# A fused attention and quantized feed-forward kernel on 8 cores: the softmax moves into one exponential per head, the weight rounding into an int8 conversion, and the queues are reordered

## The chip, the cores and the metric

The kernel runs on the eight cores of one Trainium2 chip. Every core does the same work on its own 8 of 64 batch rows, and the cores don't talk to each other. The metric is the device time of one execution in microseconds, which is that of the slowest core.

## The reference: what is computed

`x` is 64 batches of 64 tokens by 512 features. The core of it, for one batch:

```
h  = x[b] @ per-subject matrix + per-subject bias            # "cond1", 64x64
q, k, v = h @ Wq.T, h @ Wk.T, h @ Wv.T                       # 16 heads of 32
s  = q k^T / sqrt(32) + alibi + causal mask
x1 = x + (softmax(s) v) @ Wo.T
g  = x1[b] @ per-condition matrix                            # "cond2"
u  = quant8(hadamard(g)) @ ternary(w_up).T ; u = relu(u)^2   # feed-forward
out = x1 + quant8(hadamard(u)) @ ternary(w_down).T
```

`ternary(w)` divides by the mean of |w|, rounds to an integer and clips to -1..1. `quant8` scales each token by its largest absolute value to +-127, rounds and clips. `softmax` subtracts each row's maximum, exponentiates and divides by the row's sum.

## The kernel before, in words

A core's 8 batches are 4 **pairs** of 128 tokens; every function below takes the pair as its first argument (0 to 3). There are no loops around the whole: five instruction queues are written out by hand, one call under the other, and semaphores tie them together. A queue works strictly in its written order, so a call that waits holds back all that stand behind it on its engine.

- **TensorE (PE)**: `cond1`, `qk(j)` (16 groups of 12 matmuls for q and k), `v_product`, `scores`, `turn_p` (transposes the softmax weights, for heads 0 to 7 and 8 to 15), `pv`, `o_product`, `cond2`, then per pair `hadamard1`, `turn_q1`, `up`, `hadamard2`, `turn_q2`, `down`. Products of float32 values are done in three passes on a high and a low part, so the other engines split every operand (`copy_hi`/`split_lo`, `split_u`/`lo_u`, ...). `keep_clock`, `fill_c` and `fill_p` issue matmuls whose result nobody reads.
- **ScalarE (ACT)**: the copies out of PSUM (`copy_qk`, `copy_v`, `copy_pt`, `copy_o`, `copy_g`), `exp`, `w_round` (scales the raw feed-forward weights and adds 12582912, which rounds them), `w_abs_sum` for w_down, `relu`, `square`, `split_u`, `copy_upper`, and the scalings `scale_y1`, `scale_y2`.
- **VectorE (DVE)**: `add_alibi`, `row_max`, `less_max`, `exp_sum`, `exp_recip`, `clip_low` and `clip_high` for the ternary weights, and in the feed-forward `max1`, `scale1`, `round1`, `copy_q1t`, `farthest_stage`, `lo_u`, `last_stage`, `max2`, `scale2`, `round2`, `copy_q2t`, `add_out`.
- **GpSimd (POOL)**: gathers of the per-batch matrices, `less_max` for heads 8 to 15, `normalize`, and two of the Hadamard stages on `gT` (`turn_g`).
- **SyncE (SP)** issues the loads and stores.

The softmax of a pair goes through two halves r of 8 heads. In each, `row_max` gives 8 maxima per token; `less_max` subtracts them over 8 x 64 columns (on DVE for r = 0, on POOL for r = 1); `exp` is one activation over all 512 columns; `exp_sum` adds up each head's 64.

The raw w_up and w_down share two staging buffers (`late` and `hid`): w_down's two halves are loaded when `clip_low` has read the rounded w_up out of them. The same buffers then serve the feed-forward (`sq`, `out_sb` in `late`), so its first steps wait for the last weights to leave.

Once the attention of all pairs is through, the feed-forward of pair 3 is the last chain: `up(3)`, `relu`, `square`, `farthest_stage(3)`, `hadamard2(3)`, `last_stage(3)`, `max2(3)`, `scale2(3)`, `last_round2`, `last_turn_q2`, `last_down`, `last_add_out`.

## Time and profile before

| | us |
|---|---|
| three runs, median (lowest to highest) | 136.69 (136.29 to 137.38) |
| the profiled execution, its own time | 136.42 |
| span of its slowest core (core 4), first to last instruction | 134.3 |
| spans of the eight cores | 129.3 to 134.3 |
| busy in core 4's span: PE / DVE / ACT / POOL | 117.6 / 89.0 / 74.5 / 46.6 |

The span leaves out 2.1 us at the ends of the execution. All times further down are from core 4 unless another core is named, in microseconds from the first instruction of that core. TensorE has two clock levels, 2.4 and 1.2 GHz; the profile prints the granted clock as a share of full speed, so 1.00 is 2.4 GHz throughout and 0.63 is a stretch that is mostly at 1.2 GHz.

### The profile page before, as it was taken

What the parts mean: (1) busy time and instruction counts of PE and PEld (TensorE: products, weight loads), DVE (VectorE), ACT (ScalarE), POOL (GpSimd) and SP (SyncE); (2) the same over time, 40 slices, a digit from 0 to 9 for tenths busy, and PEclk for the clock granted to TensorE, in tenths of its full rate; (3) what the DMA queues carried; (4) which work ended last, traced back from release to release, by engine and by line L of the source; (5) the groups of instructions that cost most, each with busy time, mean ns of one, the idle gap of its engine ahead of it and who ended that gap; (6) DMA issues with size and microseconds to landing.
All of it is one profiled execution on the core that took longest, in us unless ns stands there. A gap on an engine that the chain in (4) does not pass through costs nothing.

```text
span 134.3 us, 3250 instructions; the slowest of 8 cores (129.3 to 134.3 us)
## 1 busy us (share of the span) xinstructions
PE 117.6 (88%) x1363; PEld 92.3 (69%) x1363; DVE 89.0 (66%) x173; ACT 74.5 (55%) x123; POOL 46.6 (35%) x46
## 2 busy tenths in 40 slices
PE   6907999999999999786999999679898969879981
PEld 2306679999999888575786797569686566637451
DVE  1125433039974639726878789894989999976972
ACT  4033338458499957594898475646932923472020
POOL 1873600005967994413838930493000000000000
PEclk9996589999999999999999999986999999999999
DMA  2987999996000188200000000000000020020102
GB/s 22 267 231 56 345 301 344 323 320 221 13 15 0 29 272 260 81 0 0 7 0 0 15 5 0 0 5 0 0 5 0 0 83 0 2 78 35 43 5 78
DMA packets 5790, 11.62 MB, mean 86 GB/s; under 512 B 656, under 2 KB 1040, under 8 KB 5776
## 3 DMA queue, kind: packets, MB, share of 16 engines
q1 hardware_dynamic: 4944, 10.10, 24.7%
q10 hardware_dynamic: 544, 1.05, 2.9%
q0 software_dynamic: 288, 0.26, 0.8%
q8 instruction: 11, 0.18, 0.5%
q14 instruction: 3, 0.02, 0.1%
HBM read 10.36 MB, written 1.05 MB: 85 GB/s over the span
## 4 chain that ended last, share of the span: by engine, by line
PE 56%; DVE 17%; DMA 13%; ACT 7%; issue 4%; POOL 1%; DVEq 0%
PE bank L403 23%; DMA hid<-downT 7%; PE bank L546 6%; PE bank L530 5%; DMA bias_rows<-bias_table,idx_sb 4%; PE bank L360 4%; PE bank L379 4%; PE bank L509 3%; DVE hid L1080 3%; PE bank L396 2%; PE bank L451 2%; DVE u L1069 2%; ACT hid_upper L800 2%; DVE up_w L978 2%; DMA idx_sb<-idx 2%
## 5 line engine op out<-in xcount | busy, mean ns | idle before, releaser
L360 PE MATMUL bank<-up_w 128*128 128x512 bf16 x47 | 11.6, 380 | 0.0
L1324 POOL TENSOR_TENSOR s<-s,srow 128x512 f32<-128x512 f32 x8 | 8.4, 1053 | 8.0 <-DVE srow L1012 8.0
L1311 POOL TENSOR_TENSOR wv_lo<-v_kd,wv_hi 128x1024 fp32r<-128x1024 f32 x2 | 4.8, 2409 | 16.0 <-ACT wv_hi L711 16.0
L530 PE MATMUL bank<-q1T,up_w 128*128 128x128 bf16 x128 | 9.0, 233 | 1.1 <-DVE q1T L1061 1.1
L1296 POOL DMA_INDIRECT w_in<-w,row_idx x8 | 9.3, 1159 | 1.8 <-issue 1.5
L281 POOL TENSOR_TENSOR gT<-gT 128x256 f32<-128x256 f32 x12 | 8.5, 731 | 2.6 <-ACT gT L770 2.3
L403 PE MATMUL bank<-h_hi,wk_hi 128*128 128x256 f32 x32 | 9.3, 291 | 0.0
L1006 DVE TENSOR_REDUCE srow<-s 128x8 f32<-128x512 f32 x8 | 5.4, 678 | 5.8 <-ACT s L748 5.7
L360 PE MATMUL bank<-y 128*128 128x512 bf16 x24 | 8.2, 511 | 1.2 <-DVE y L1146 1.2
L403 PE MATMUL bank<-h_hi,wq_hi 128*128 128x256 f32 x32 | 9.2, 288 | 0.0
L530 PEld LDWEIGHTS bank<-q1T,up_w 128*128 128x128 bf16 x128 | 8.1, 104 | 1.6 <-DVE q1T L1061 1.4
L732 ACT ACTIVATE k_bd<-bank,slot_mask 128x256 f32<-128x256 f32 x16 | 6.6, 475 | 4.3 <-PE bank L403 4.3
L403 PE MATMUL bank<-h_lo,wk_hi 128*128 128x256 f32 x32 | 9.0, 281 | 0.0
L403 PE MATMUL bank<-h_lo,wq_hi 128*128 128x256 f32 x32 | 9.0, 281 | 0.0
L403 PE MATMUL bank<-h_hi,wk_lo 128*128 128x256 f32 x32 | 9.0, 281 | 0.0
L403 PE MATMUL bank<-h_hi,wq_lo 128*128 128x256 f32 x32 | 9.0, 280 | 0.0
L546 PE MATMUL bank<-had_signs,u_hi 128*128 128x256 f32 x32 | 8.3, 297 | 0.7 <-DVE u_lo L1073 0.5
L955 DVE TENSOR_TENSOR h_lo<-bank,h_hi 128x512 fp32r<-128x512 f32 x4 | 2.8, 691 | 8.9 <-ACT h_hi L720 8.9
L284 POOL TENSOR_TENSOR s<-s,srow 128x512 f32<-128x512 f32 x4 | 4.7, 1166 | 11.4 <-DVE srow L997 11.4
L805 ACT ACTIVATE hid<-hid,sc 128x1024 f32<-128x1024 f32 (+1 forms) x4 | 4.1, 1036 | 6.9 <-DVE sc L1095 6.9
L990 DVE SCALAR_TENSOR_TENSOR s<-bank,cst_sb 128x512 f32<-128x512 f32 x8 | 5.4, 684 | 3.9 <-PE bank L451 3.9
L546 PE MATMUL bank<-had_signs,u_lo 128*128 128x256 f32 x32 | 7.8, 280 | 0.0
(135 smaller groups left out, 343.9 us busy)
## 6 DMA issues: line engine op xcount, KB each, us to landing
x_in<-x SPq DMA_DIRECT2D x4, 256.0 KB, 6.5
k_bd<-wkT ACTq DMA_DIRECT2D x2, 512.0 KB
s<-wqT SPq DMA_DIRECT2D x1, 1024.0 KB, 8.6
v_kd<-wvT SPq DMA_DIRECT2D x1, 1024.0 KB, 10.8
late<-upT SPq DMA_DIRECT2D x1, 1024.0 KB
hid<-upT SPq DMA_DIRECT2D x1, 1024.0 KB, 17.6
late<-downT SPq DMA_DIRECT2D x1, 1024.0 KB
hid<-downT SPq DMA_DIRECT2D x1, 1024.0 KB, 9.3
```

The lines of the kernel that those rows point to most:

```text
L281: eng.tensor_tensor(dv[:, :, n], sv[:, :, 0], sv[:, :, 1], op).then_inc(done, 1)
L360: pe.matmul(dst, bf[:, 0:P], bf[:, 0:512], start=True, stop=True)
L379: mm = pe.matmul(dst[f * T:f * T + T, e, m, :], rows[r, n:n + T], w[r, :], start=not on_top, stop=(m == KC - 1 or not on_top))
L403: mm = pe.matmul(dst, lhs(a, k), rhs(b, k), start=(k == 0 and n == 0), stop=(k == KC - 1 and n == 2))
L530: mm = pe.matmul(ps45[:, m * P:(m + 1) * P], up_w[:, k, m * P:(m + 1) * P], q1T[:, k, :], start=(k == 0), stop=(k == KC - 1))
L546: mm = pe.matmul(dst, piece[:, 4 * half + 2 * apart + odd, :], neighbour_signs[odd], start=(odd == 0 and piece is u_hi), stop=(odd == 1 an ...
L732: ins = act.activation(k_bd[:, 2 * group:2 * group + 2, m, h, :], src.rearrange("p (c t) -> p c t", c=2), ACT.Copy, scale=slot_mask[:, h:h ...
L990: dve.scalar_tensor_tensor(s[:, c % 2, heads(r), :].rearrange("p h k -> p (h k)"), bank[r], DH ** -0.5, alibi[:, heads(r), :].rearrange("p ...
L1006: dve.tensor_reduce(srow[:, 1, heads(r)], s[:, c % 2, heads(r), :], AX.X, ALU.add).then_inc(d_sum, 1)
L1296: pool.indirect_dma_start(dst, None, table, bass.IndirectOffsetOnAxis(ap=rows, axis=0)).then_inc(done, 16)
L1311: pool.tensor_tensor(part(w_lo["wv"], *k), staged("wv", *k), part(w_hi["wv"], *k).bitcast(F32), ALU.subtract).then_inc(p_wvlo, 1)
L1324: pool.tensor_tensor(s[:, c % 2, heads(r), :], s[:, c % 2, heads(r), :], srow[:, 2, heads(r)].unsqueeze(2).broadcast_to([P, 8, T]), ALU.mu ...
```

## The change

1. **Softmax.** `less_max` and `exp_sum` are gone, on DVE and on POOL. `row_max` writes the negated maximum, and `exp` becomes eight activations of 64 columns, one per head, with that maximum as the bias and with an accumulator output that gives the row's sum.
2. **Weight rounding.** `w_round` writes int8 instead of adding a large constant to a float, into other buffers (`u` for w_up, `wo_stage` for w_down). One `clip` on DVE, from int8 to bf16, takes the place of `clip_low` and `clip_high`. The staging buffers are free when `w_round` is done, so the loads of w_down wait for `a_fround`. Since the rounded weights now lie in `u` and `wo_stage`, some first uses of these buffers wait for `clip`.
3. **Fillers.** `fill_c(0, 2)`, `fill_p(1, 3)`, `fill_c(1, 4)` and `fill_c(2, 4)`, 13 matmuls in all, are gone. Those from `fill_c(3, 3)` on stay.
4. **Order.** All five queues but SP's are rewritten.

```diff
             def exp(c, r):
-                act.wait_ge((d_less, p_less)[r], c + 1)
-                act.activation(s[:, c % 2, heads(r), :], s[:, c % 2, heads(r), :], ACT.Exp).then_inc(a_exp, 1)
+                act.wait_ge(d_max, 2 * c + r + 1)
+                if c >= 1:
+                    act.wait_ge(d_recip, 2 * (c - 1) + r + 1)
+                for h in range(8 * r, 8 * r + 8):
+                    ins = act.activation(s[:, c % 2, h, :], s[:, c % 2, h, :], ACT.Exp, bias=srow[:, 0, h:h + 1], accum_out=srow[:, 1, h:h + 1])
+                ins.then_inc(a_exp, 1)
...
             def w_round(n, half):
                 act.wait_ge(d_ftotal, 3 * n + 3)
-                act.activation(ffn_stage(half), ffn_stage(half), ACT.Copy, bias=MAGIC, scale=wsum[:, n, 4:5]).then_inc(a_fround, 1)
+                if n == 1:
+                    act.wait_ge(p_wolo, 1)
+                act.activation(ffn_rounded(n, half), ffn_stage(half), ACT.Copy, scale=wsum[:, n, 4:5]).then_inc(a_fround, 1)
...
-            def clip_low(n, half):
+            def clip(n, half):
                 dve.wait_ge(a_fround, 2 * n + half + 1)
-                dve.tensor_scalar(ffn_half(n, half), ffn_stage(half), MAGIC, -1.0, ALU.subtract, ALU.max).then_inc(d_fclip, 1)
-
-            def clip_high(n, half):
-                dve.wait_ge(d_fclip, 2 * n + half + 1)
-                dve.tensor_scalar(ffn_half(n, half), ffn_half(n, half), 1.0, None, ALU.min).then_inc(d_fready, 1)
+                dve.tensor_scalar(ffn_half(n, half), ffn_rounded(n, half), -1.0, 1.0, ALU.max, ALU.min).then_inc(d_fready, 1)
...
-            fill_c(2, 4)
-            pv(3)
+            o_product(3)
             hadamard2(1, 0)
             hadamard2(1, 1)
-            o_product(3)
...
-            down(2)
+            down(1)
             hadamard2(3, 0)
             hadamard2(3, 1)
+            down(2)
             keep_clock(21, up_w[:, 0, :], bank[6])
```

ScalarE's queue from its first `exp` on. Before (`s<-s` is `exp`, `late` and `hid` are written by `w_round`, `pT` by `copy_pt`, `v_kd` by `copy_v`, `k_bd` and `qT` by `copy_qk`):

```order
L716 ACTIVATE wo_hi<-gT 128x512 x2
L748 ACTIVATE s<-s 128x512
L732 ACTIVATE k_bd<-bank,slot_mask 128x2x128 x4
L748 ACTIVATE s<-s 128x512
L813 ACTIVATE late<-late,wsum 128x2048
L735 ACTIVATE qT<-bank 128x256
L813 ACTIVATE hid<-hid,wsum 128x2048
L754 ACTIVATE pT<-bank 128x512
L743 ACTIVATE v_kd<-bank 64x256 x4
L754 ACTIVATE pT<-bank 128x512
```

And in the changed kernel, whose `w_round` writes `u`:

```order
L724 ACTIVATE k_bd<-bank,slot_mask 128x2x128 x2
L743 ACTIVATE s,srow<-s,srow 128x64 x8
L724 ACTIVATE k_bd<-bank,slot_mask 128x2x128 x4
L743 ACTIVATE s,srow<-s,srow 128x64 x8
L708 ACTIVATE wo_hi<-wo_stage 128x1024
L708 ACTIVATE wo_hi<-gT 128x512 x2
L750 ACTIVATE pT<-bank 128x512 x2
L724 ACTIVATE k_bd<-bank,slot_mask 128x2x128 x2
L735 ACTIVATE v_kd<-bank 64x256 x4
L727 ACTIVATE qT<-bank 128x256
L811 ACTIVATE u<-late,wsum 128x2048
```

The exponentials are eight instructions each and stand ahead of `split_wo` and `copy_pt`; both `w_round` of w_up stand behind `copy_v(0)`.

VectorE's queue between the feed-forward of pair 1 and that of pair 2 (`u<-late` is `farthest_stage`, `hid<-bank` `last_stage`, `wo_stage<-hid` `round2`, `wo_stage<-bank` `copy_q2t`, `q<-y` `round1`, `x_in` `add_x(3)`). Before:

```order
L1069 TENSOR_TENSOR u<-late 128x512 x2
L1036 TENSOR_SCALAR sc<-sc 128x1
L1038 RECIPROCAL sc<-sc 128x1
L1040 TENSOR_SCALAR sc<-sc 128x1
L1073 TENSOR_TENSOR u_lo<-u,u_hi 128x512 x2
L1016 TENSOR_TENSOR oT_lo<-bank,oT_hi 128x2x2x128
L982 TENSOR_SCALAR down_w<-down_w 128x2048 x2
L1080 TENSOR_TENSOR hid<-bank,hid_upper 128x2x256
L1055 TENSOR_SCALAR q<-y 128x512
L1080 TENSOR_TENSOR hid<-bank,hid_upper 128x2x256
L1105 TENSOR_SCALAR wo_stage<-hid 128x1024
L1020 TENSOR_TENSOR x_in<-bank,x_in 128x512
```

And in the changed kernel:

```order
L1001 TENSOR_TENSOR oT_lo<-bank,oT_hi 128x2x2x128
L976 TENSOR_SCALAR down_w<-wo_stage 128x2048
L1056 TENSOR_TENSOR u<-late 128x512 x2
L1088 TENSOR_SCALAR sc<-sc,wsum 128x1
L1060 TENSOR_TENSOR u_lo<-u,u_hi 128x512
L1016 TENSOR_REDUCE sc<-bank 128x1
L1060 TENSOR_TENSOR u_lo<-u,u_hi 128x512
```

`split_o(3)` and the last `clip` now come ahead of `farthest_stage(1)`, and no clip stands behind `lo_u`; `max1(2)` has moved from ahead of `farthest_stage(1)` to between its two `lo_u`.

TensorE's last rows. Before (`L571` is `down`, the group of 21 `keep_clock`, `L581` `last_turn_q2`, `L592` `last_down`):

```order
L558 MATMUL bank<-ident_bf,wo_stage 128x128 x8
L360 MATMUL bank<-up_w 128x512 x3
L571 MATMUL bank<-down_w,wo_stage 128x512 x8
L546 MATMUL bank<-had_signs,u_hi 128x256
```

And at the end of the changed kernel:

```order
L542 MATMUL bank<-had_signs,u_lo 128x256
L567 MATMUL bank<-down_w,wo_stage 128x512 x8
L356 MATMUL bank<-up_w 128x512 x21
L577 MATMUL bank<-ident_bf,wo_stage 128x128 x8
```

`down(2)` has moved from ahead of `hadamard2(3)` to behind it, right before the 21 fillers; on VectorE `add_out(2)` stands between `max2(3)` and `scale2(3)`.

## Rows read from the trace of the kernel before

**Rows 1.** Spans of the cores and their granted clock

```profile
core 3: 129.3 us, clock 0.970
core 4: 134.3 us, clock 0.960
```

**Rows 2.** Stretches: length, busy (count) of PE, PEld, DVE, ACT, POOL; clock, DMA share, GB/s

```profile
38.00:50.00 12.00, 12.00 (x161) 10.51 (x160) 5.95 (x9) 10.75 (x19) 9.83 (x6) 1.00 0.27 79
50.00:65.00 15.00, 12.62 (x150) 10.12 (x154) 9.50 (x17) 10.31 (x19) 5.88 (x7) 1.00 0.26 86
65.00:80.00 15.00, 15.00 (x280) 12.04 (x266) 12.90 (x26) 11.31 (x18) 9.92 (x11) 1.00 0.02 4
80.00:97.00 17.00, 14.44 (x191) 12.28 (x191) 14.27 (x35) 11.09 (x20) 6.01 (x7) 0.90 0.00 1
...
88.60:93.20 4.60, 4.56 (x42) 4.57 (x43) 2.89 (x10) 2.45 (x4) 3.34 (x4) 0.63 0.02 4
```

**Rows 3.** ScalarE in order: start us, us, line, what; its groups by shape below

```profile
57.07 1.91 ACT L809 ACTIVATE down_w<-hid 128x2048 bf16<-128x2048 f32 x1 [1.54 <-DMA hid<-downT]
58.89 0.19 ACT L809 ACTIVATION_READ_ACCUMULATOR down_w<-hid 128x1 f32 x1
58.98 0.61 ACT L748 ACTIVATE s<-s 128x512 f32<-128x512 f32 x1
66.22 2.00 ACT L813 ACTIVATE late<-late,wsum 128x2048 f32<-128x2048 f32 x1
68.11 0.62 ACT L748 ACTIVATE s<-s 128x512 f32<-128x512 f32 x1
...
L805 ACT ACTIVATE hid<-hid,sc 128x1024 f32<-128x1024 f32 x3 | 3.4, 1141 | 3.5 <-DVE sc L1095 3.5
L743 ACT ACTIVATE v_kd<-bank 64x256 f32<-64x256 f32 x16 | 6.0, 376 | 0.1
L805 ACT ACTIVATE hid<-hid,sc 128x512 f32<-128x512 f32 x1 | 0.7, 722 | 3.4 <-DVE sc L1095 3.4
L816 ACT ACTIVATE first_act<-y 128x1 f32<-128x1 f32 x1 | 0.2, 202 | 0.0
```

**Rows 4.** VectorE's first `row_max`: start us, us, line, what

```profile
35.60 0.69 DVE L997 TENSOR_REDUCE srow<-s 128x8 f32<-128x512 f32 x1
```

**Rows 5.** The chain that ended last, in order of time: start us, us, what

```profile
33.21 1.03 PE bank L451 x32
...
88.64 2.94 PE bank L530 x32
91.58 1.61 PE bank L509 x8
```

**Rows 6.** Core 3's TensorE at the same two steps

```profile
85.19 1.96 PE L530 MATMUL bank<-q1T,up_w 128*128 128x128 bf16 x32 [0.52 <-DVE q1T L1061]
86.99 1.11 PE L509 MATMUL bank<-cst_sb,gT 128*128 128x128 f32 x8
```

**Rows 7.** VectorE in the feed-forward: start us, us, line, what

```profile
93.82 1.28 DVE L1069 TENSOR_TENSOR u<-late 128x512 f32<-128x512 f32 x2
...
106.40 1.29 DVE L1069 TENSOR_TENSOR u<-late 128x512 f32<-128x512 f32 x2
119.43 1.28 DVE L1069 TENSOR_TENSOR u<-late 128x512 f32<-128x512 f32 x2
```

**Rows 8.** The end on TensorE: start us, us, line, what

```profile
123.54 4.71 PE L360 MATMUL bank<-up_w 128*128 128x512 bf16 x21
128.72 0.73 PE L581 MATMUL bank<-ident_bf,wo_stage 128*128 128x128 bf16 x8 [0.47 <-DVE wo_stage L1128]
```

**Rows 9.** Core 4's TensorE ahead of `up(1)`

```profile
87.73 0.38 PE L520 MATMUL bank<-ident_bf,q 128*128 128x128 bf16 x4 [1.47 <-DVE hid L1080]
```

**Rows 10.** VectorE's clips by shape: names, shapes, count | busy us, mean ns | idle

```profile
L978 DVE TENSOR_SCALAR up_w<-hid 128x2048 bf16<-128x2048 f32 x1 | 2.3, 2271 | 1.1 <-ACT hid L813 1.1
L982 DVE TENSOR_SCALAR down_w<-down_w 128x2048 bf16<-128x2048 bf16 x2 | 1.3, 684 | 0.0
```

More of the change, by code:

```diff
@@ L25 @@
 I32 = mybir.dt.int32
+I8 = mybir.dt.int8
 P = 128
@@ L341, in _ @@
             for half in range(2):
-                sp.wait_ge(d_fclip, half + 1)
+                sp.wait_ge(a_fround, half + 1)
                 load_ffn_weight(sp, 1, half)
@@ L666, in _ @@
             hadamard2(0, 1)
+            turn_p(3, 0)
             cond2(2)
+            turn_p(3, 1)
             turn_q1(1)
+            pv(3)
             up(1, 0)
@@ L687, in _ @@
             hadamard2(2, 0)
-            turn_q2(1)
             hadamard2(2, 1)
             fill_c(3, 5)
-            down(1)
+            turn_q2(1)
             turn_q1(3)
@@ L780, in relu @@
                 if f == 0:
[L781 removed]
+                    act.wait_ge(a_fround, 3)
                 else:
@@ L840, in _ @@
             copy_qk(8)
+            exp(0, 0)
             copy_qk(9)
+            copy_qk(10)
+            exp(0, 1)
             split_wo()
-            exp(0, 0)
-            copy_qk(10)
+            copy_pt(0, 0)
+            copy_pt(0, 1)
             copy_qk(11)
-            exp(0, 1)
+            copy_v(0)
+            copy_qk(12)
             w_round(0, 0)
-            copy_qk(12)
+            exp(1, 0)
+            copy_qk(13)
+            copy_o(0)
+            copy_qk(14)
             w_round(0, 1)
-            copy_pt(0, 0)
-            copy_v(0)
-            copy_pt(0, 1)
-            copy_o(0)
-            copy_qk(13)
+            exp(1, 1)
+            copy_v(1)
             w_abs_sum(1, 0)
-            copy_v(1)
-            copy_qk(14)
-            exp(1, 0)
+            copy_g(0)
+            copy_pt(1, 0)
+            copy_qk(15)
+            copy_pt(1, 1)
             w_abs_sum(1, 1)
-            exp(1, 1)
-            copy_qk(15)
-            copy_pt(1, 0)
-            copy_pt(1, 1)
-            copy_g(0)
             copy_v(2)
             copy_o(1)
+            exp(2, 0)
             w_round(1, 0)
-            exp(2, 0)
+            exp(2, 1)
             copy_v(3)
-            exp(2, 1)
             scale_y1(0)
-            w_round(1, 1)
-            copy_g(1)
             copy_pt(2, 0)
             copy_pt(2, 1)
-            copy_o(2)
+            copy_g(1)
+            w_round(1, 1)
             relu(0, 0)
@@ L879, in _ @@
             relu(0, 1)
+            copy_o(2)
             square(0, 1)
+            exp(3, 0)
             split_u(0, 0)
             split_u(0, 1)
+            exp(3, 1)
             scale_y1(1)
@@ L885, in _ @@
             copy_g(2)
-            exp(3, 0)
-            exp(3, 1)
+            copy_pt(3, 0)
+            copy_pt(3, 1)
+            copy_o(3)
             relu(1, 0)
@@ L891, in _ @@
             square(1, 1)
-            copy_pt(3, 0)
-            copy_pt(3, 1)
             split_u(1, 0)
             split_u(1, 1)
-            copy_o(3)
             scale_y2(0)
@@ L1066, in farthest_stage @@
                 dve.wait_ge(a_sq, 2 * f + 2)
+                if f == 0:
+                    dve.wait_ge(d_fready, 2)
                 if f >= 1:
@@ L1102, in round2 @@
                 dve.wait_ge(a_y2, f + 1)
+                if f == 0:
+                    dve.wait_ge(d_fready, 3)
                 if f >= 1:
@@ L1108, in copy_q2t @@
                 dve.wait_ge(s_q2t, f + 1)
+                if f == 0:
+                    dve.wait_ge(d_fready, 4)
                 if f >= 1:
@@ L1226, in _ @@
             last_stage(0, 1)
-            exp_sum(3, 0)
+            max2(0)
             copy_q1t(1)
-            max2(0)
-            exp_recip(3, 0)
-            exp_sum(3, 1)
-            exp_recip(3, 1)
             scale2(0)
-            back1(1)
-            back2(0)
-            max1(2)
+            split_o(3)
+            clip(1, 1)
             farthest_stage(1, 0)
             farthest_stage(1, 1)
+            back2(0)
+            lo_u(1, 0)
+            max1(2)
+            lo_u(1, 1)
             scale1(2)
-            lo_u(1, 0)
-            lo_u(1, 1)
-            split_o(3)
-            clip_high(1, 0)
-            clip_high(1, 1)
-            last_stage(1, 0)
-            round1(2)
-            last_stage(1, 1)
             round2(0)
             add_x(3)
+            round1(2)
+            last_stage(1, 0)
+            last_stage(1, 1)
+            copy_q2t(0)
             copy_q1t(2)
             max2(1)
+            turn_g(3)
             scale2(1)
-            copy_q2t(0)
-            turn_g(3)
             farthest_stage(2, 0)
@@ L1270, in _ @@
             scale2(2)
+            back1(3)
+            copy_q2t(1)
             back2(1)
-            back1(3)
-            add_out(1)
             round2(2)
-            copy_q2t(2)
             farthest_stage(3, 0)
             farthest_stage(3, 1)
+            back2(2)
             lo_u(3, 0)
             lo_u(3, 1)
-            back2(2)
-            add_out(2)
+            add_out(1)
+            copy_q2t(2)
             last_stage(3, 0)
@@ L1284, in _ @@
             max2(3)
+            add_out(2)
             scale2(3)
+            back2(3)
             last_round2()
-            back2(3)
             last_copy_q2t(1)
@@ L1351, in _ @@
             lo_wv(1)
-            gather_w2(1)
-            less_max(0, 1)
             normalize(0, 0)
```

149 lines of the change are left out of this document (60 added, 89 removed).

## The prediction

> **What bounds the kernel now.** I read the spans of the cores first [rows 1]: about one per cent of mean clock separates cores that are four to five microseconds apart in span, so the slow ones lose something at a few places and not evenly. The busy table by stretches comes second [rows 2]. Up to 80 us TensorE is full or nearly so, with one hole of 2.4 us in 50 to 65. From 80 on VectorE is: 14.27 of 17 us up to 97. ScalarE is never the bound, but look at its numbers between 38 and 97 us: 10.75, 10.31, 11.31 and 11.09, which is 43.5 of 59 us. It has 15.5 us left there, and that is where the change puts its work. Third, the chain of waits [rows 5]: in the middle it goes through `up(1)` and `hadamard1(2)`, which take 2.94 and 1.61 us on core 4, against 1.96 and 1.11 on core 3 [rows 6]; the granted clock there is 0.63, a mixture of 2.4 and 1.2 GHz [rows 2]. VectorE starts `farthest_stage(1)` at 93.82 [rows 7] because it has first waited for `hadamard1(2)`. From there to the end every stage is a hand-over between VectorE, ScalarE and TensorE.
>
> **The price of the new exponential.** Before, one call costs ScalarE 0.62 us, of which some 0.1 overlaps with the next, so 0.52 [rows 3]. Now it is eight activations of 64 columns, each with a per-partition operand and an accumulator read. No row shows such a piece, so I build it. Two activations with a per-partition operand and SBUF source take 1141 ns at 1024 columns and 722 at 512 [rows 3], which is 0.82 ns per column, and leaves 0.35 us for 64 columns. The overlap with the next: `w_round` lasts 2.00 us but the next starts after 1.89, so 0.11. The accumulator read lasts 0.19 and delays what follows by 0.09 (58.89 to 58.98). One head is 0.35 - 0.11 + 0.09 = 0.33, and a call of eight 2.65 us. The upper end is no overlap of the activations at all, as the `v_kd` copies show, which last 376 ns and follow each other at about that pace: 8 x (0.35 + 0.09) = 3.5; I do not expect it, since those copies move 64 partitions to others. The lower end is an operand that costs nothing: the 128x1 activation takes 202 ns, so 64 columns take 0.25, less 0.11, plus 0.09, times eight: 1.85. I take 2.65, since it comes from rows of the same operand kind and memory. Eight calls add 8 x (2.65 - 0.52) = 17.0 us to ScalarE, more than the 15.5 that were free. **ScalarE becomes the bound of the attention half.**
>
> The Trainium skill (VectorE: DVE Perf Modes, section on the TRN2 errata) gives ScalarE from SBUF to SBUF 224 cycles plus one per column, 240 ns for 64 columns. [...] The same section advises at least 512 columns per operation, which speaks against the split; the trace agrees, since 8 x 64 columns come to five times the price of 512.
>
> **What ScalarE's queue then does.** It starts earlier. `scores(0)` still ends at 34.24, as the same work stands ahead of it [rows 5]. VectorE no longer has the two sums of w_up (2.3 us each) in front of `add_alibi`, which with `row_max` takes 0.7 each: the first exponential can start at 35.65, where before `row_max(0, 0)` only began at 35.60 [rows 4]. From there to the end of `exp(3, 1)` I add up everything in the queue, by pace: 8 exponentials 21.2; six `k_bd` copies at 0.37, 2.2; four `qT` at 0.28, 1.1; `split_wo` 2.0; eleven 512-column copies (`copy_pt`, `copy_o`, `copy_g`) at 0.5, 5.5; sixteen `v_kd` at 0.39, 6.3; four `w_round` at 1.9, 7.6; two `w_abs_sum` at 1.91, 3.8; `scale_y1(0)` 0.6; two `relu` and two `square` 2.2; two `split_u` 1.1. That is 53.6, so `exp(3, 1)` ends at 89.3 if ScalarE is never idle. I followed the other queues to see whether it is: the only wait I find is about 0.3 us for the scale of w_up. So 89.5. Behind it stand `scale_y1(1)` and `copy_upper(0)` (0.6 each, 90.7), then `last_stage(0)` (1.3), `max2(0)` (1.15) and `copy_q1t(1)` (0.4) on VectorE, and `up(1, 0)` starts at 93.6 against 88.64, **5.0 us late**.
>
> **What is given back.** (a) The late `up(1)` finds less in its way. Before, `farthest_stage(1)` had to wait for `hadamard1(2)` behind a slow `up(1)`; now it waits for its own squares only, 3.5 us after the start of `up(1, 0)` (0.95 for the half, then relu and square twice on ScalarE): 97.1 against 93.82 [rows 7], 3.3 late. (b) From `farthest_stage(1)` to the end of `copy_q1t(2)` VectorE took 8.4 us. Now it has 7.5: the clips of w_down (two at 0.64 in pace, [rows 10]) and `split_o(3)` (0.6) are gone from there, `back2(0)` (0.2), a `scale1` that was hidden and `copy_q2t(0)` (0.6) have come in. 2.4 late. (c) `copy_q2t(0)` is then missing ahead of `farthest_stage(2)`: 107.9 against 106.40, 1.5 late. (d) Up to `farthest_stage(3)` VectorE loses `copy_q2t(1)` and `add_out(1)` from the crowded part, 0.65 on the path each time it counts, a little more by better packing: 120.1 against 119.43, 0.65 late. From there to `last_stage(3)` nothing changes.
>
> **The tail costs again.** Before, `down(2)` stood ahead of `hadamard2(3)`, in a wait of TensorE. Now it is 8 matmuls of 512 columns behind it, 1.75 us, and the 21 fillers (4.71 us, pace 4.55, [rows 8]) follow: `last_turn_q2` cannot start before 6.3 us after `hadamard2(3)`, where before it started 5.0 after (128.72 less 123.7). VectorE needs 5.0 + 0.65 (`add_out(2)`) + 0.15 (`back2(3)`) = 5.8, so the fillers are last: 1.3 us more. If they weren't, 0.8 would remain.
>
> **Parts at nothing.** The saved DVE time of the attention half (four `less_max` and eight `exp_sum`) is idle time there, because the sums now end when ScalarE's exponential ends. POOL's four `less_max` likewise. The clip from int8 may take 0.7 to 2.3 us, by the clips of the trace in their fastest and slowest form [rows 10]; at each of its four places ScalarE is in an exponential meanwhile, so it is hidden up to 2.4 us. The load of w_down comes free about 5 us later, at 49.3, but ScalarE wants it only at 58.5, where before it waited for it, 1.54 us for the second half alone [rows 3]; this gain is inside the sum of the queue. The new waits on `clip` (`d_fready`) and on `w_round` are met by VectorE's order. The 13 fillers were 0.2 us each in TensorE's waits: no time by themselves.
>
> **Sum.** 0.65 + 1.3 = 1.95 us on a span of 134.3: 136.3. With the 2.1 us around the span that is 138.4, against 136.42 of this execution and 136.69 in the median. I forecast **138.4**, 1.2% slower. About 1% is what a measurement of this kernel can tell from no change.
>
> **Rivals.**
> - *The exponentials are cheaper than built.* In a saturated queue all eight counts move `exp(3, 1)`, and I find the end moving with it nearly one to one. At 1.85 us a call it ends 6.4 us sooner; then the bound goes back to TensorE and VectorE, and only some 4 of them can be kept, since `up(1, 0)` would be 1.4 early and core 3 shows that the later part gains no more than its clock dip: 134.4, faster. For it: five of the six terms of a head are fixed costs that might overlap. Against: the rows with the same operand. At 2.3 us a call the two effects cancel: 136.4, no change. This is the middle case.
> - *TensorE slows while it waits.* ScalarE as the bound leaves holes on TensorE: by my count about 2.6 us at 71.5 (`turn_p(2, 1)` behind `exp(2, 1)`), where fillers stood, 2.4 us ahead of `hadamard2(0)` (behind `exp(3, 0)` and `split_u(0)`), and 1.8 in pieces from there to `up(1)`. On core 4 before, holes of 1.47 and 0.5 us came right before the stretch at 0.63 [rows 5, 9]. If the fall comes at `up(1)`, where the path is, it costs what cores 3 and 4 differ in there, 1.0 + 0.5, and about 0.3 more in `o_product(3)` behind it: 138.4 + 1.8 = 140.2. The Trainium skill (TensorE: Matmul & The Clock Gate, part on the HAM clock gate) has the throttled level as the default that activity releases, which would make removed fillers a cost of this kind; the trace shows such a fall on half of the cores, with the fillers in place.
> - *No part shows up*, since ScalarE's new work falls into its waits. The counts speak against it: 17.0 into 15.5. Its time would be that of the tail alone, less the dip of 1.5: 136.5, in the middle case too.
>
> **Chances.** Forecast 0.37 (137.3 to 139.6, from calls of 2.5 to 2.8 us), middle case 0.22, clock fall 0.24, cheap exponentials 0.17. The range takes in the middle, most of the clock case and the edge of the cheap one: 134.8 to 140.6. Of the forecast a fifth lies within 1% of the time before. Faster 0.18, same 0.29, slower 0.53.
>
> **What the profile will show.** Right: 64-column exponentials of about 0.33 us in pace, with ScalarE over 95% busy from 36 to 89 us; `exp(3, 1)` ending near 89.5; `up(1)` near 93.6; VectorE with waits for ScalarE in the attention half; the fillers running into `last_turn_q2` with no wait between. It would be wrong if a call takes under 2.4 us, if ScalarE has idle time from 36 to 89, if the end isn't decided by pair 3's chain behind `up(1)`, or if the granted clock falls at another place than before.

## The result: 4.1% slower, over three times what was forecast

| | us |
|---|---|
| after, median of 10 runs (lowest to highest) | 143.17 (142.10 to 146.76) |
| before, median of 10 runs beside them | 137.33 (136.29 to 137.99) |
| after / before | 1.041 (95%: 1.036 to 1.046) |
| forecast, and its range | 138.4 (134.8 to 140.6) |
| the profiled execution of after: time, span of its slowest core | 142.9, 141.1 |

The direction was right, and the time lies outside the range. The ratios here and below leave out the runs in which one die showed a lower clock than the other or the whole was over 1.5% above the fastest, while medians and ranges count every run, so the two can differ, and where no ratio stands, too few runs were left for one.

### The profile page after: what moved, and what is told of

It is laid out like the page before. It is cut to its first block, busy times and chain, and to the rows that moved or that the text cites. A ratio compares the mean times of both kernels' runs of the same rounds, so it can differ in the third digit from the quotient of the medians.

```text
span 141.1 us, 3343 instructions; the slowest of 8 cores (137.3 to 141.1 us)
## 1 busy us (share of the span) xinstructions
PE 119.0 (84%) x1350; PEld 94.3 (67%) x1350; DVE 77.7 (55%) x157; ACT 89.6 (64%) x243; POOL 38.5 (27%) x42
## 4 chain that ended last, share of the span: by engine, by line
PE 35%; ACT 32%; DVE 13%; issue 12%; DMA 6%; POOL 1%; DVEq 0%; ACTq 0%
ACT s L743 14%; PE bank L399 11%; PE bank L356 5%; PE bank L526 5%; DMA bias_rows<-bias_table,idx_sb 5%; PE bank L447 3%; ACT late L780 3%; ACT v_kd L735 2%; PE bank L392 2%; DVE hid L1069 2%; PE bank L375 2%; ACT late L784 2%; PE bank L542 2%; DVE u L1056 2%; ACT down_w L805 1%
## 5 line engine op out<-in xcount | busy, mean ns | idle before, releaser
L743 ACT ACTIVATE s<-s,srow 128x64 f32<-128x64 f32 x64 | 21.3, 336 | 1.6 <-DVE srow L991 1.6
L1299 POOL TENSOR_TENSOR s<-s,srow 128x512 f32<-128x512 f32 x8 | 8.7, 1085 | 32.3 <-DVE srow L997 32.3
L743 ACT ACTIVATION_READ_ACCUMULATOR s<-s,srow 128x1 f32 x64 | 12.1, 190 | 0.0
L526 PE MATMUL bank<-q1T,up_w 128*128 128x128 bf16 x128 | 10.2, 253 | 2.0 <-DVE q1T L1046 2.0
L526 PEld LDWEIGHTS bank<-q1T,up_w 128*128 128x128 bf16 x128 | 9.5, 117 | 2.8 <-DVE q1T L1046 2.5
L456 PE MATMUL bank<-cst_sb,s 128*128 128x128 f32 x32 | 4.9, 279 | 5.5 <-POOL s L1299 5.5
L780 ACT ACTIVATE late<-bank 128x512 f32<-128x512 f32 x8 | 4.6, 589 | 5.7 <-PE bank L526 5.7
L356 PE MATMUL bank<-up_w 128*128 128x512 bf16 x34 | 8.2, 379 | 0.0
L1275 POOL DMA_INDIRECT w_in<-w,row_idx x8 | 7.7, 962 | 1.7 <-issue 1.2
## 6 DMA issues: line engine op xcount, KB each, us to landing
v_kd<-wvT SPq DMA_DIRECT2D x1, 1024.0 KB, 10.8
```

The source lines that it names most:

```text
L356: pe.matmul(dst, bf[:, 0:P], bf[:, 0:512], start=True, stop=True)
L456: mm = pe.transpose(bank[r][:, m * P:(m + 1) * P], s[:, c % 2, j:j + 2, :].rearrange("p h k -> p (h k)"), ident)
L526: mm = pe.matmul(ps45[:, m * P:(m + 1) * P], up_w[:, k, m * P:(m + 1) * P], q1T[:, k, :], start=(k == 0), stop=(k == KC - 1))
L743: ins = act.activation(s[:, c % 2, h, :], s[:, c % 2, h, :], ACT.Exp, bias=srow[:, 0, h:h + 1], accum_out=srow[:, 1, h:h + 1])
L780: act.activation(half_blocks(sq, half), bank[4 + half], ACT.Relu).then_inc(a_relu, 1)
L1275: pool.indirect_dma_start(dst, None, table, bass.IndirectOffsetOnAxis(ap=rows, axis=0)).then_inc(done, 16)
```

## The profile after

All times are from core 7, the slowest. The cores [rows 1]:

```profile
core 4: 137.3 us, clock 0.963
...
core 7: 141.1 us, clock 0.939
```

The same four stretches as in [rows 2], with the same columns:

```profile
38.00:50.00 12.00, 9.95 (x85) 8.74 (x84) 7.52 (x10) 10.69 (x37) 7.86 (x6) 0.86 0.00 0
50.00:65.00 15.00, 14.50 (x169) 11.94 (x167) 5.79 (x9) 14.92 (x48) 4.24 (x5) 1.00 0.46 145
65.00:80.00 15.00, 11.65 (x188) 9.47 (x191) 7.55 (x18) 14.88 (x50) 3.95 (x6) 0.98 0.02 3
80.00:97.00 17.00, 14.20 (x269) 11.85 (x263) 12.26 (x27) 13.91 (x46) 7.92 (x11) 0.90 0.01 2
```

ScalarE, the fourth busy column, is full from 50 to 80 us (29.8 of 30), and TensorE, which was full before between 65 and 80, has 11.65 of 15. The bound has moved as forecast. But two things are not as forecast: ScalarE has 10.69 of 12 us in the first stretch, and from 36 to 89 us it is busy for 49.94 of 53, 94% where over 95% was forecast; and TensorE's clock is 0.86 in the first stretch, where it was 1.00.

ScalarE's groups of the exponential, with the count, busy us and mean ns, and the instructions that read out the row sums; then VectorE's two groups of clips [rows 10]:

```profile
L743 ACT ACTIVATE s<-s,srow 128x64 f32<-128x64 f32 x64 | 21.3, 336 | 1.6 <-DVE srow L991 1.6
L743 ACT ACTIVATION_READ_ACCUMULATOR s<-s,srow 128x1 f32 x64 | 12.1, 190 | 0.0
L976 DVE TENSOR_SCALAR down_w<-wo_stage 128x2048 bf16<-128x2048 int8 x2 | 2.4, 1222 | 0.0
L976 DVE TENSOR_SCALAR up_w<-u 128x2048 bf16<-128x2048 int8 x2 | 2.4, 1221 | 1.5 <-ACT u L811 1.5
```

ScalarE in order of time: the start of the first exponential, the only two waits of over 0.2 us that the view shows up to the last one, and the last exponential itself:

```profile
35.81 0.35 ACT L743 ACTIVATE s<-s,srow 128x64 f32<-128x64 f32 x1 [1.64 <-DVE srow L991]
36.16 0.33 ACT L743 ACTIVATE s<-s,srow 128x64 f32<-128x64 f32 x1
...
49.43 2.00 ACT L811 ACTIVATE u<-late,wsum 128x2048 int8<-128x2048 f32 x1 [1.25 <-DVE wsum L972]
...
83.13 0.60 ACT L780 ACTIVATE late<-bank 128x512 f32<-128x512 f32 x1 [1.51 <-PE bank L526]
...
91.84 0.33 ACT L743 ACTIVATE s<-s,srow 128x64 f32<-128x64 f32 x1
```

The first wait is for the scale of w_up, which needs `w_total(0)` behind `scores(1)`; the second is `relu(0, 0)` waiting for `up(0, 0)`. TensorE at those places and at `up(1)` [rows 5, 6] shows why both are late:

```profile
44.08 0.66 PE L456 MATMUL bank<-cst_sb,s 128*128 128x128 f32 x4 [2.05 <-POOL s L1299]
46.58 1.99 PE L447 MATMUL bank<-k_bd,qT 64*64 64x128 f32 x32
...
77.53 0.65 PE L456 MATMUL bank<-cst_sb,s 128*128 128x128 f32 x4 [2.97 <-POOL s L1299]
...
79.39 1.92 PE L447 MATMUL bank<-k_bd,qT 64*64 64x128 f32 x32 [0.21 <-ACT pT L750]
81.24 2.75 PE L526 MATMUL bank<-q1T,up_w 128*128 128x128 bf16 x32
...
96.75 3.44 PE L526 MATMUL bank<-q1T,up_w 128*128 128x128 bf16 x31 [0.32 <-DVE q1T L1046]
```

In the middle of `turn_p(0)` and of `turn_p(2)`, TensorE waits 2.05 and 2.97 us (below, such a wait is a **hole**), each time for `normalize`, which waits for ScalarE's exponentials. The work behind the hole then runs slowly: `scores` takes 1.99 and 1.92 us, where the same 32 matmuls took 1.03 before [rows 5], and `up` 2.75 and 3.44, where it can take 1.96 [rows 6].

The other cores show that the slow work is what ScalarE then waits for. On cores 0 to 2 the hole in `turn_p(0)` is 1.75 to 1.86 us long and the clock stays at 1.00 behind it; `scores(1)` takes 1.10 us, and ScalarE does not wait for the scale of w_up. On cores 3 to 7 it is 1.88 to 2.07 us long, the clock falls, and ScalarE waits 1.14 to 1.29 us; from the first to the last exponential these cores need 55.6 to 56.0 us, cores 0 to 2 only 54.6 to 54.7. The hole in `turn_p(2)` (2.94 to 2.97 us) is followed by a fall on all eight cores. Core 0:

```profile
44.28 0.65 PE L456 MATMUL bank<-cst_sb,s 128*128 128x128 f32 x4 [1.86 <-POOL s L1299]
...
46.29 1.10 PE L447 MATMUL bank<-k_bd,qT 64*64 64x128 f32 x32
```

The end on VectorE and TensorE [rows 7, 8]:

```profile
101.57 1.29 DVE L1056 TENSOR_TENSOR u<-late 128x512 f32<-128x512 f32 x2 [2.58 <-ACT late L784]
...
112.67 1.29 DVE L1056 TENSOR_TENSOR u<-late 128x512 f32<-128x512 f32 x2 [0.45 <-ACT late L784]
125.15 1.29 DVE L1056 TENSOR_TENSOR u<-late 128x512 f32<-128x512 f32 x2 [1.31 <-ACT late L784]
```

```profile
129.29 1.90 PE L567 MATMUL bank<-down_w,wo_stage 128*128 128x512 bf16 x8
131.03 4.70 PE L356 MATMUL bank<-up_w 128*128 128x512 bf16 x21
135.56 0.61 PE L577 MATMUL bank<-ident_bf,wo_stage 128*128 128x128 bf16 x8
```

`down(2)`, the fillers and `last_turn_q2` follow each other with no wait.

## The experiments

Two theories. **A**: ScalarE's 17 us are the bound, and the holes that ScalarE makes on TensorE let its clock fall, which sends the work back to ScalarE late. **B**: the new order, the late sums of w_up and the tail are at fault. In the expectations, "before" is the kernel before and a "fall" is one of the granted clock.

**A yardstick.** In every kernel, the first exponential starts at a different time on each core (33.7 to 36.6 us in the changed kernel), since the clock falls at start-up for longer or shorter; in the profiled runs of both kernels, cores 0 to 3 are also at 0.81 from 28 to 36 us. This scatter is as large as what is looked for. So I read from each profile three pieces per core: the start of the first exponential, from there to the start of the last exponential instruction (I), and from there to the end (II). Where the queues have another order, other work lies ahead of that last instruction, so between the old and the new order only I + II compares. Ranges are over the eight cores.

| kernel | I | II | I + II | time, median | before beside it |
|---|---|---|---|---|---|
| before | 46.1 to 48.7 | 45.4 to 47.1 | 91.5 to 95.8 | 137.33 | |
| after | 54.6 to 56.0 | 47.9 to 49.4 | 103.6 to 105.3 | 143.17 | 137.33 |
| after + 34 fillers | 53.0 to 53.1 | 47.9 to 48.1 | 101.0 to 101.2 | 141.59 | 136.39 |
| after + the 13 old fillers | 56.7 to 58.7 | 47.9 to 48.1 | 104.7 to 106.7 | 144.09 | 136.18 |
| after, one exponential per call | 43.1 to 44.4 | 49.2 to 49.6 | 92.3 to 93.7 | 132.41 | 137.08 |
| after, half of the calls in eight | 46.6 to 47.6 | 47.8 to 49.3 | 94.4 to 96.8 | 133.94 | 137.08 |
| after, softmax of before | 46.0 to 46.2 | 50.1 to 51.3 | 96.1 to 97.3 | 137.20 | 137.08 |
| before + softmax part | 67.0 to 70.8 | 43.2 to 43.4 | 110.2 to 114.0 | 155.07 | 136.39 |
| before + int8 + half softmax | 54.8 to 58.4 | 43.3 to 44.7 | 98.4 to 103.1 | 143.09 | 136.18 |
| before without its 13 fillers | 45.4 to 48.5 | 45.4 to 47.0 | 91.4 to 95.5 | 136.57 | 136.18 |
| before + int8 part | 45.9 to 46.8 | 45.4 to 47.1 | 91.3 to 93.3 | 133.94 | 136.39 |

### Fill the holes

```diff
             turn_p(0, 0)
+            keep_clock(9, kept, bank[6])
             turn_p(0, 1)
...
             turn_p(2, 0)
+            keep_clock(13, up_w[:, 0, :], bank[6])
             turn_p(2, 1)
...
+            keep_clock(6, up_w[:, 0, :], bank[6])
             hadamard2(0, 0)
...
+            keep_clock(3, up_w[:, 0, :], bank[6])
             cond2(2)
...
+            fill_c(2, 3)
             turn_q1(1)
```

> The changed kernel with 34 fillers put into the five holes that its trace shows on TensorE (9 inside turn_p(0), 13 inside turn_p(2), 6 ahead of hadamard2(0), 3 ahead of cond2(2), 3 ahead of turn_q1(1)), nothing else changed. Theory A (ScalarE's 17 us of exponentials are the bound, and the 3 us beyond my sum are TensorE at 1.2 GHz after holes that ScalarE makes): the granted clock stays at 1.00 from 40 to 104 us and the time falls by 2 to 3.5 us, to 139.7 to 141.2. Theory B (the new order is at fault: late sums of w_up and the tail; the clock is a by-product): within 1 us of 143.2.

Measured: 141.59, 1.038 (1.029 to 1.046) of before; theory A's 139.7 to 141.2 is missed by 0.4. The clock of the kernel with fillers, core 7, over the stretches of the three falls (columns as above):

```profile
44.00:50.00 6.00, 5.57 (x122) 4.79 (x122) 4.42 (x8) 5.94 (x19) 4.02 (x4) 1.00 0.06 11
...
76.00:84.00 8.00, 7.47 (x148) 6.48 (x148) 5.72 (x11) 7.97 (x25) 2.85 (x4) 1.00 0.01 3
...
92.00:97.00 5.00, 5.00 (x50) 4.59 (x51) 3.72 (x9) 3.66 (x7) 2.40 (x3) 1.00 0.04 10
```

and of the changed kernel, core 7:

```profile
44.00:50.00 6.00, 5.92 (x59) 5.37 (x60) 3.27 (x6) 4.69 (x12) 5.79 (x5) 0.72 0.00 0
...
76.00:84.00 8.00, 6.26 (x113) 5.41 (x121) 4.25 (x10) 6.40 (x13) 3.86 (x5) 0.79 0.02 3
...
96.00:101.00 5.00, 4.68 (x76) 4.52 (x70) 2.92 (x7) 2.52 (x5) 1.79 (x3) 0.66 0.03 10
```

0.72, 0.79 and 0.66 became 1.00, and so it is on all eight cores from 40 to 104 us. ScalarE now has 5.94 of 6 and 7.97 of 8 us, and the yardstick falls by 2.5 to 4.3 us to the same 101.0 to 101.2 on all eight cores. The time fell less, because the slowest core had lost its time elsewhere:

```profile
core 6: 139.8 us, clock 0.951
core 7: 135.0 us, clock 0.986
```

Core 6 starts its first exponential at 38.8 us and core 7 at 34.0; from there both take 101.0. On core 1 the first exponential starts at 35.4, near the forecast's 35.65, and its span is 136.4, where the forecast had 136.3.

### Put the old fillers back, and take them out of the kernel before

```diff
+            fill_c(0, 2)
             pv(1)
...
+            fill_p(1, 3)
             turn_p(2, 0)
...
+            fill_c(1, 4)
             scores(3)
...
+            fill_c(2, 4)
             turn_q1(1)
```

> The changed kernel with the 13 fillers it dropped put back, each group behind the nearest step of the new order: two ahead of pv(1), three ahead of turn_p(2, 0), four ahead of scores(3), four ahead of turn_q1(1). The yardstick is the time from the first exponential to the end on each core, 103.6 to 105.3 us in the changed kernel and 101.0 on every core with 34 fillers inside the holes. If the missing fillers let the clock fall, it comes down to about 101 to 102. If the holes are new and lie elsewhere (inside turn_p, behind the exponentials), it stays at 103 to 105.5 and the clock falls at 79 us as in the changed kernel; only the fall near 97 may go.

Measured: 144.09, 1.065 (1.058 to 1.072). II lost its fall at `up(1)`, with four fillers ahead of `turn_q1(1)`; I became 57 to 59 us, and core 7 shows the fall behind the hole of `turn_p(2)`:

```profile
76.00:84.00 8.00, 6.42 (x86) 4.25 (x87) 2.10 (x6) 5.02 (x8) 3.74 (x5) 0.66 0.00 1
```

The four fillers ahead of `scores(3)` now stand behind that hole: they run at 1.2 GHz for 1.89 us, and `relu(0, 0)`, which needs `up(0, 0)` behind them, waits 3.82 us instead of 1.51. Three of the four groups do not lie in the new holes.

The other direction removes the four calls from the kernel before.

> The kernel before without its 13 fillers, nothing else. From the first exponential to the end it has 91.5 us on cores without a fall of the clock and 93.6 to 95.8 on the others. If these fillers kept the clock in the old order, further falls show between 50 and 90 us and the slowest core loses 1 to 3 us. If not, the yardstick stays at 91.5 to 95.8 and the time within 1%.

Measured: 136.57 against 136.18, and a yardstick of 91.4 to 95.5, as before. The missing fillers are not the cause at the first two falls; these holes are new, and lie where ScalarE's exponentials end late. At `up(1)` the four put back did keep the clock, which is worth the 1.4 us of piece II.

### Take ScalarE's work away

```diff
-                for h in range(8 * r, 8 * r + 8):
-                    ins = act.activation(s[:, c % 2, h, :], s[:, c % 2, h, :], ACT.Exp, bias=srow[:, 0, h:h + 1], accum_out=srow[:, 1, h:h + 1])
+                ins = act.activation(s[:, c % 2, heads(r), :], s[:, c % 2, heads(r), :], ACT.Exp)
```

> The changed kernel with all its orders, but each exponential is one activation of 512 columns again; the subtraction of the maxima and the row sums are left out (the sums are set to 1), so ScalarE's 17 us are gone and nothing comes back to VectorE or GpSimd. Theory A (ScalarE's queue is the bound, with TensorE at 1.2 GHz behind the holes it makes): the end comes 9 us or more before that of the changed kernel, 134 or less, and TensorE doesn't fall between 40 and 80 us. Theory B (the new order, the late sums of w_up and the tail cost the time): it stays within 3 us of the changed kernel, 140 or more.

The second kernel does this for r = 0 only. Where the exponential is a single call, both kernels leave out the subtraction of the maxima and the row sums (the sums are set to 1), so nothing of it goes back to VectorE.

> As the kernel with one exponential per call, but only for heads 0 to 7; heads 8 to 15 keep eight activations (again the subtraction and the sums of heads 0 to 7 are left out). 8.5 of ScalarE's 17 us are gone. If ScalarE is saturated throughout, the gain is about linear in the time taken from it: half of what the kernel with one exponential per call gains. If the bound goes over to TensorE and VectorE when only part is removed, it has most of that gain already: within 1.5 us of it.

Measured: 132.41 and 133.94, against 137.08 of before. Taking 8.5 us from ScalarE takes some 9 off the yardstick (104.1 to 95.4, means of the eight cores), the other 8.5 only 2.4 (93.0). So the cost is not linear: it sets in where ScalarE's queue becomes longer than the other engines' work. Both measure what ScalarE's time costs in the new order, and not a version that could be used.

### One part alone in the old order

> The kernel before, its order and its fillers kept, with the softmax part of the change alone: less_max and exp_sum gone, eight exponentials of 64 columns. Theory A: ScalarE gets 17.0 us more where 15.5 are free, so it is slower by 3 to 6 us, 140 to 143, without the new order. Theory B: the exponentials go into ScalarE's waits, within 1.5 us of the kernel before.

Measured: 155.07, 1.140 (1.128 to 1.152). Theory A had 140 to 143, so it was right in the direction and far off in the size. VectorE's largest wait on core 4, in us, times and longest:

```profile
DVE srow L1005 <- ACT s L748: 21.1, 7, 4.3
```

Against 9.2 us in the changed kernel. The yardstick is 111.6 in the mean, where the changed kernel has 104.1, and the time is 12 us longer. Int8 rounding alone takes 1.4 off the yardstick and up to 2.5 off the time (the next run), so the new order is worth 6 and some 10 us to the split exponentials. Theory B, by which the order holds the loss, is false for this softmax.

> The kernel before, its order kept, with the int8 rounding alone (one clip in the place of clip_low, none in that of clip_high, w_down loaded when w_round is done). VectorE loses about 5 us of clips and the load of w_down starts about 1.2 to 2.3 us sooner, which ScalarE waits for on the slow cores. Theory A: faster by 1 to 2.5 us, since this part costs ScalarE nothing. Theory B has it neutral as well, within 1 us, since there it isn't among the causes.

Measured: 133.94, 0.984 (0.975 to 0.994). With more runs below it was 0.995 (0.987 to 1.002), so a gain of half a per cent to one and a half, not clear of none.

### The new order with the old softmax, and half and half

> The changed kernel with int8 rounding, its orders and its fillers, but the softmax of the kernel before: maxima subtracted on VectorE and GpSimd, one exponential of 512 columns, sums on VectorE, each placed right behind row_max and right ahead of exp_recip. Nothing is left out of the computation. Theory A: ScalarE's queue is free again, so it ends near the kernel with int8 alone in the old order, 132 to 136. Theory B: the order itself costs, so it stays at 139 or more.

Measured: 137.20 against 137.08. Between the two theories: the order costs nothing against the time before, but it does not hold the gain of int8 rounding either. With the same softmax and int8 rounding, the yardstick is 96.5 in the new order and 92.2 in the old (means of the eight cores), all of it in piece II, and the first exponential starts 1.1 us sooner. So the new order costs some 3 us with the old softmax and gives some 10 with the split one. Which of its moves costs them is not shown. The split softmax itself is then worth the rest, 137.20 to 143.17, some 6 us in the new order.

The hybrid keeps eight exponentials for heads 8 to 15 and gives heads 0 to 7 their old softmax:

```diff
             def exp(c, r):
+                if r == 0:
+                    act.wait_ge(d_less, c + 1)
+                    act.activation(s[:, c % 2, heads(r), :], s[:, c % 2, heads(r), :], ACT.Exp).then_inc(a_exp, 1)
+                    return
                 act.wait_ge(d_max, 2 * c + r + 1)
```

> The changed kernel with 28 fillers at the start, and with eight exponentials per call only for heads 8 to 15; heads 0 to 7 subtract the maxima and sum on VectorE, as before, with one exponential of 512 columns. Nothing is left out. ScalarE loses 8.5 us, VectorE takes back eight operations of 0.65 us, GpSimd's four subtractions stay away. If the bound is only ScalarE's last 8.5 us, it comes close to the kernel with half of the exponentials, 133.9, plus at most what VectorE's 5 us cost: 133 to 136. If VectorE's work is as dear as ScalarE's, 137 or more.

> The hybrid (heads 8 to 15 one exponential per head, heads 0 to 7 as before, new order, int8 rounding) with the 18 start-up fillers of both kernels, since the ten extra ones did not even out the starts. If the ten don't matter, the same as with them: 133.5 to 136, and 95.5 to 96.5 us from the first exponential to the end.

> The same hybrid with int8 rounding in the order of the kernel before. It takes four sums from VectorE and four subtractions from GpSimd, and gives ScalarE 8.5 us. The full softmax change in the old order cost 18.7 us on the slowest core, since copies out of PSUM stood behind the exponentials. If the old order can't hold half of it either, it costs about half of that, 140 or more; if only the last 8.5 us hurt, as in the new order, 132 to 135.

Measured: 134.85 against 137.44 with the ten start-up fillers, 137.68 against 136.18 without them. The expectation of 133.5 to 136 for the second was missed. The yardstick is 95.4 to 96.5 in both, 8 to 9 us under the changed kernel; that the hybrid differs from the kernel before is not shown either way. The two profiled executions took 133.55 and 138.01 us, and on their slowest cores the first exponential starts at 35.3 and 39.9. In the old order the half split, with int8 rounding, measured 143.09, 1.057 (1.047 to 1.067): 7 us even at half the dose, so what ScalarE can take depends on the order of its queue.

### The tail

```diff
             down(1)
+            down(2)
             hadamard2(3, 0)
             hadamard2(3, 1)
-            down(2)
```

with `add_out(2)` ahead of `last_stage(3, 0)` and `back2(3)` behind `last_round2` on VectorE.

> The changed kernel with the tail in the order of before: down(2) ahead of hadamard2(3), add_out(2) ahead of last_stage(3), back2(3) behind last_round2. Theory A: only the fillers behind down(2) and add_out(2) are undone, minus 1.3 us or less, 141.9 to 142.7. Theory B: the order of the tail holds much of the loss, minus 2.5 us or more.

Measured: 144.83, 1.061 (1.055 to 1.068), slower than the changed kernel (1.041) and outside both expectations; piece II is 50.4 to 50.5. TensorE at its end, core 7:

```profile
127.69 1.90 PE L567 MATMUL bank<-down_w,wo_stage 128*128 128x512 bf16 x8 [2.26 <-DVE wo_stage L1104]
...
131.33 4.71 PE L356 MATMUL bank<-up_w 128*128 128x512 bf16 x21
136.51 0.73 PE L577 MATMUL bank<-ident_bf,wo_stage 128*128 128x128 bf16 x8 [0.47 <-DVE wo_stage L1123]
```

`down(2)` now waits 2.26 us for `copy_q2t(2)`, which the new order has moved behind `lo_u(3)`, and holds `hadamard2(3)` back. So moved back alone, with `copy_q2t(2)` where the new order has it, `down(2)` costs time.

### Start-up, and versions faster than both

Twenty-eight fillers at the very start in place of 18:

> The changed kernel with 28 instead of 18 fillers at the very start (10 more, 2.1 us at 2.4 GHz, in a hole of 3.2 to 4.2 us in which TensorE waits for the first bias on every core). In the traces so far the clock falls in that start-up hole on most cores, and stays low for 3 to 13 us, so the first exponential starts anywhere from 33.7 to 38.8 us; that lottery lies over every comparison. If the ten fillers keep the clock, the first exponentials of all cores start within 1 us of each other, and the slowest core gains about 1 us: 141 to 142.5. If they only push the first bias matmuls back, 143 or more. The holes of the attention half are as in the changed kernel, so the falls at 46, 79 and 97 us stay.

> The kernel with 28 fillers at the start plus the 34 fillers in five holes of the attention half. Theory A: against the kernel with the start-up fillers alone, which it is run beside, it takes off what the falls of TensorE's clock cost, 3 to 4 us (2.8 in ScalarE's queue up to the last exponential, 1.3 at up(1)): 137 to 139. If the falls cost nothing on the path, the two are equal within 1 us.

Measured: 142.85 and 140.53, against 137.44. The first expectation fell: the first exponentials still start at 32.7 to 37.0 us, and in the second kernel at 31.9 to 39.0, which also put its time above the 137 to 139 expected. On the yardstick, the pair again shows the holes' worth: 102.2 to 105.3 against 100.9 to 101.1. What start-up is like, core 4 and then core 7 of the second kernel:

```profile
12.00:16.00 4.00, 3.67 (x72) 2.83 (x72) 1.09 (x3) 1.20 (x2) 3.42 (x2) 0.50 0.91 241
16.00:20.00 4.00, 4.00 (x14) 2.67 (x13) 0.56 (x1) 0.00 (x0) 0.00 (x0) 0.50 1.05 302
20.00:24.00 4.00, 4.00 (x20) 4.00 (x20) 0.00 (x0) 1.53 (x3) 0.00 (x0) 0.50 0.97 301
```

```profile
12.00:16.00 4.00, 4.00 (x58) 2.91 (x51) 1.29 (x2) 1.09 (x3) 3.32 (x2) 1.00 1.02 327
```

Core 4 runs at 1.2 GHz from 12 to 24 us though it is never idle from 16 on; core 7 never falls. They start the first exponential 7.1 us apart and end 7.1 apart, 140.0 and 132.9.

TensorE's wait for the first bias tells which cores fall. With 18 fillers it is 2.6 to 4.3 us long on the changed kernel's cores, and all eight fall. With 28 fillers (these two kernels, the hybrid and the int8 kernel below, 32 cores), the eight cores with waits of 0.24 to 0.82 us never fall, and the 24 with 0.86 to 2.16 us all do; core 7 above had 0.78 and core 4 had 2.02. The wait does not tell how long the low clock lasts: cores with 1.78 and 2.02 us stayed low up to 24 us, others with 1.87 and 2.02 up to 18 or so.

In the kernel before with int8 rounding, fillers for the fall at `up(1)`:

```diff
             hadamard2(0, 1)
+            keep_clock(7, up_w[:, 0, :], bank[6])
             cond2(2)
             turn_q1(1)
```

> The kernel before with int8 rounding alone (133.9 us) plus seven fillers right behind hadamard2(0), ahead of cond2(2), in the hole before turn_q1(1). Theory A, in which holes of TensorE of over a microsecond are what lets its clock fall: no core falls to 1.2 GHz at up(1), and the slowest core gains up to 1.5 us, 132 to 133.5. If such holes don't matter there: 133.9 or, by the time of the fillers themselves, up to 0.5 more.

Measured: 136.41 against 137.08, above both expectations. From `up(0)` to `up(1)` it takes 12.5 us on core 0, where int8 rounding alone takes 11.0. The fillers held back `cond2(2)`, and with it ScalarE's `copy_g(2)` and what stands behind it:

```profile
83.86 0.60 ACT L774 ACTIVATE gT<-bank 128x512 f32<-128x512 f32 x1 [1.58 <-PE bank L382]
```

The hole moved from `turn_q1(1)` to `up(1, 0)`, 1.96 us long on core 0, and four of the eight cores still fall behind it. With `fill_c(2, 3)` behind `cond2(2)` instead:

> The kernel before with int8 rounding alone (0.984 of the time before), with 28 fillers at the start and three fillers behind copy_g(2), ahead of turn_q1(1), where the earlier seven stood ahead of cond2(2) and held it back. If fillers that delay nothing keep the clock, the slowest core gains another 1 to 2 us: 131.5 to 133.5. If they don't keep it, 134.

> The kernel before with int8 rounding and three fillers behind copy_g(2), ahead of turn_q1(1), with the 18 start-up fillers of both kernels. With the three fillers the time from the first exponential to the end was 91.3 to 91.9 us on all eight cores, against up to 93.3 with int8 rounding alone. If that holds, 0.975 to 0.985 of the time before and under the kernel with int8 rounding alone by up to 1 us.

> The kernel before with int8 rounding alone, once more and with more rounds, beside the one with three fillers: 0.984 of the time before was measured, so 0.975 to 0.993. If the int8 rounding gives nothing, 1.00.

Measured: 134.84 against 137.44; then 135.07 and 134.54 against 136.91, with ratios of 0.986 (0.976 to 0.995) for int8 rounding with the three fillers and 0.995 (0.987 to 1.002) for int8 rounding alone. The expectations of 131.5 to 133.5 for the first, 0.975 to 0.985 and 0.975 to 0.993 for the others were all missed on the slow side. The three fillers bring the yardstick to 91.2 to 92.1 on all cores, against 91.2 to 93.1. The version with them comes out faster than both kernels, by a ratio that rests on three of its twelve runs; that it beats int8 rounding alone is not shown, and its median is 0.5 us higher.

## Why the prediction was wrong

The forecast span of 136.3 was 4.8 us short of 141.1. By its own steps:

- **The price of a call** was right: 35.81 to 36.16 is 0.35 for the first head and then 0.33, the 2.65 of the sum. The rival of cheaper exponentials is out. By the cycle count of the Trainium skill (VectorE: DVE Perf Modes, The TRN2 errata) 64 columns come to 240 ns, an estimate; the trace has 336, with the operand. The advice of the same section, at least 512 columns per operation, held: a call of eight takes 2.65 us where one of 512 columns took 0.52.
- **ScalarE as the bound** was right, and so was the sum of its queue. With the holes filled, both of its waits are gone, and piece I takes 53.0 to 53.1 us; the forecast's was 53.5. The start came 0.16 late.
- **"The only wait I find is about 0.3 us"** is the step that failed first. There were 1.25 and 1.51, and `exp(3, 1)` ended at 92.3 and not 89.5: 2.6 us. I had found the hole in `turn_p(2)` (2.6 us at 71.5; it is 2.97 at 74.6) and not the one in `turn_p(0)` (2.05), and I followed the queues with TensorE at 2.4 GHz throughout. Slow `scores(1)` delays the scale of w_up, and slow `scores(3)` and `up(0)` delay `relu(0, 0)`: the fall comes back as a wait of the very engine that is the bound. The prediction names a fall at another place than before as a sign of being wrong; there were two such places.
- **`up(1)`** came another 0.4 late, and `farthest_stage(1)` came 4.8 behind it and not 3.5: 1.3 us. This is the clock rival, with its mechanism and nearly its price (1.8; piece II shows 1.4 between cores with and without it). It had a chance of 0.24, as an alternative at one place; it happened on top of the forecast, at up to three places, and at `up(1)` itself only on four of the eight cores, as before.
- **Given back**: 11.1 us to `farthest_stage(2)` (forecast 10.8) and 12.5 to `farthest_stage(3)` (12.2): 0.6 late in sum. The first 0.3 stands in the forecast's own step (c), which takes 0.9 off for a `copy_q2t(0)` that it prices at 0.6.
- **The tail**: from `farthest_stage(3)` to the end 15.95 us, against 14.87 before. I had +1.3, it is +1.1. The size was right. That the old order of the tail would give up to 1.3 back, as I expected of that run, was false.
- **Parts at nothing**: the clip from int8 took 1.22 us, inside the bounds. The removed fillers cost nothing in the old order, as said, and putting them back made the changed kernel slower. What was missing was fillers in the new holes.

Sum of the misses: 0.16 + 2.6 + 0.4 + 1.3 + 0.6 - 0.25 = 4.8. Of it, 3.9 is TensorE's clock (2.6 and 1.3), and fillers took 4.3 off the yardstick of this core. The rest of the loss against the kernel before, after the clock is mended, is what was forecast: ScalarE's queue, 101.0 against 91.5 to 95.8 from the first exponential, less a first exponential some 3 us earlier.

One reading of the rows was also wrong. The "one hole of 2.4 us" on TensorE between 50 and 65 us before is two, of 0.70 and 1.69, and no fall follows the longer one:

```profile
55.16 0.47 PE L403 MATMUL bank<-wo_hi,oT_hi 128*128 128x512 f32 x1 [0.70 <-ACT qT L735]
...
61.73 0.66 PE L460 MATMUL bank<-cst_sb,s 128*128 128x128 f32 x4 [1.69 <-POOL s L1324]
```

The Trainium skill (TensorE: Matmul & The Clock Gate, Part 1: The HAM clock gate) describes the lower level as the default that activity releases. In the attention half the trace agrees: every fall of the changed kernel stands behind a hole, and filled holes leave none. Not every hole brings one, as cores 0 to 2 show with 1.75 to 1.86 us.

What stays open is the start: the wait for the first bias tells which cores fall, but not why some are back at 2.4 GHz by 16 us and others only after 24, with the same program. Open, too, is which move of the new order costs the 3 us with the old softmax.

## What to carry to other kernels

When a change makes one engine the bound, list the holes it leaves on TensorE, and price the work behind each of them at 1.2 GHz, at every hole and not only at the one on the path; then ask whether the bound engine itself waits for that work. Fillers are worth their place only inside a hole: ahead of a step that another engine waits for, they hold that engine up, by 1.5 us with the seven ahead of `cond2(2)` and by 2.3 with the four ahead of `scores(3)`, which ran at 1.2 GHz behind a hole. And try a cost at half the dose too: half of the split was 8 to 9 us cheaper than all of it, so work put on an engine is cheap while it has free time and dear beyond it, and the order of its queue decides how much it can take.
